# Graph attention on one core: three of eight units turned by the transposing DMA, natural row order, normalisation on VectorE

### What is the reference?

```python
hw = hidden[None, :, :] * W[:, None, :]
e = jnp.einsum('knd,md->knm', hw, hidden) + b[:, None, None]
e = jax.nn.leaky_relu(e, negative_slope=LEAKY_SLOPE)
alpha = jnp.where(adj == 1, e[0], neg)
...
alpha = jax.nn.softmax(alpha, axis=-1)
return alpha @ hidden
# and then
x = _layernorm(x + _L0_gnn_ref(x, adj, L0_gnn_W, L0_gnn_b), axis=-1)
```

### Which lines change?

TURNED goes from 2 to 3, so that the transposing DMA turns three of a tile's eight units and TensorE transposes five. Tiles hold 128 consecutive rows each: x, adj and out are addressed in natural row order, and the mask is made without a rearrangement of its columns. GpSimd keeps the power; the normalisation becomes a VectorE instruction at a lag of its own. In the last tile the turned units are mixed ahead of the last two others, not behind them. The lag of the tail's steps is written in terms of TURNED, one slot later than before.

```diff
--- before.py
+++ after.py
@@ -41,7 +41,7 @@
 FLAG_SCORE = 1e15
 FLAG_PART = 32768.0
 UNITS = 8
-TURNED = 2
+TURNED = 3
 UNITS_T = UNITS - TURNED
 EXPS = UNITS_T // 2 + TURNED % 2
 
@@ -59,9 +59,9 @@
     BLOCKS = BANK // P
     assert D == P and N == UNITS * BANK and QUARTERS * 2 == UNITS
 
-    x_rows = x_d.rearrange("(a p b) d -> p a b d", p=P, b=2)
-    adj_rows = adj_d.rearrange("(a p b) m -> b p a m", p=P, b=2)
-    out_rows = out_d.rearrange("(a p b) d -> b p a d", p=P, b=2)
+    x_rows = x_d.rearrange("(a b p) d -> p a b d", p=P, b=2)
+    adj_rows = adj_d.rearrange("(a b p) m -> b p a m", p=P, b=2)
+    out_rows = out_d.rearrange("(a b p) d -> b p a d", p=P, b=2)
 
     ctx = ExitStack()
     with ctx:
@@ -70,14 +70,6 @@
 
         def ps(name, shape, dt):
             return ctx.enter_context(nc.psum_tensor(name, shape, dt))
-
-        def in_rows(ap):
-
-            return ap.rearrange("q (a p b) -> q a b p", p=P, b=2)
-
-        def in_blocks(ap):
-
-            return ap.rearrange("q (a b p) -> q a b p", p=P, b=2)
 
         def sem(name):
             return ctx.enter_context(nc.semaphore(name))
@@ -253,6 +245,10 @@
             if k >= 0:
                 eng.wait_ge(mixed, UNITS * (k // UNITS_T) + k % UNITS_T + 1)
 
+        def is_last(tile):
+
+            return isinstance(tile, int) and tile == TILES - 1
+
         def exists(tile):
 
             return not isinstance(tile, int) or 0 <= tile < TILES
@@ -300,6 +296,7 @@
         HI_LAG = T_LAG
         LO_LAG = T_LAG + 1
         MIX_LAG = T_LAG + 2
+        NORM_LAG = MIX_LAG + 17
 
@@ -385,7 +382,7 @@
                 if not first(i, 2):
                     pool.wait_ge(masked_ready, QUARTERS * i - 2 * QUARTERS + c + 1)
                 settled(pool)
-                nc.gpsimd.tensor_scalar(in_blocks(mask[:, s, cols]), in_rows(adj[:, s, cols]), -1.0, BIG,
+                nc.gpsimd.tensor_scalar(mask[:, s, cols], adj[:, s, cols], -1.0, BIG,
                                         ALU.add, ALU.mult).then_inc(mask_ready, 1)
 
             def leaky(i, s, c):
@@ -393,16 +390,10 @@
                 pool.wait_ge(relu_ready, QUARTERS * i + c + 1)
                 nc.gpsimd.tensor_tensor(part, part, relu[:, c % 2, :], ALU.add).then_inc(leaky_ready, 1)
 
-            def normalise(i, s):
+            def deviation(i, s):
                 pool.wait_ge(eps_added, i + 1)
                 nc.gpsimd.tensor_tensor(rstd[:, s:s + 1], var_eps[:, s:s + 1], minus_half[:, :],
                                         ALU.pow).then_inc(rstd_ready, 1)
-                pool.wait_ge(rstd_ready, i + 1)
-                if not first(i, 2):
-                    pool.wait_ge(stored[s], 8 * (i - s))
-                settled(pool)
-                nc.gpsimd.tensor_scalar(normed[:, s, :], y[:, s, :], mean_var[:, s, 0:1], rstd[:, s:s + 1],
-                                        ALU.subtract, ALU.mult).then_inc(norm_ready, 1)
 
             for c in range(QUARTERS):
                 make_mask(0, 0, c)
@@ -414,7 +405,7 @@
                         if exists(i) and not first(i, HEAD) and c < QUARTERS - 1:
                             leaky(i, s, c)
                         if c == 1 and exists(i - 3):
-                            normalise(i - 3, 1 - s)
+                            deviation(i - 3, 1 - s)
                         if exists(i + 1):
                             make_mask(i + 1, 1 - s, c)
 
@@ -426,7 +417,7 @@
                 pair(j)
 
 
-            normalise(TILES - 1, 1)
+            deviation(TILES - 1, 1)
             pool.wait_ge(flag_ready, 1)
             general = pool.value_load(flag_word[0:1, 0:1], min_val=0, max_val=1)
             with pool.If(general > 0):
@@ -543,12 +534,18 @@
                     if g == TURNED and not first(i):
                         pe.wait_ge(y_ready, i)
                     mix_unit(i, g)
-                    if g == UNITS - 1:
+                    if g == UNITS - 1 and not is_last(i):
                         mix_turned(i, off % 2, 0)
+                    if is_last(i) and g == UNITS - 3:
+                        mix_turned(i, off % 2, 0)
+                    if is_last(i) and g == UNITS - 2:
+                        for n in range(1, TURNED):
+                            mix_turned(i, off % 2, n)
                 for n in range(1, TURNED):
                     off, u = back_t(j, r, MIX_LAG + UNITS + n - 1)
-                    if u == 0 and exists(2 * j + off):
-                        mix_turned(2 * j + off, off % 2, n)
+                    i = 2 * j + off
+                    if u == 0 and exists(i) and not is_last(i):
+                        mix_turned(i, off % 2, n)
 
             def mix_block(m, hi, lo, begin, end):
 
@@ -566,7 +563,8 @@
                 n = probT_slot(i, g)
                 for k in range(BLOCKS):
                     last = mix_block(g * BLOCKS + k, probT_hi[:, n, P * k:P * k + P], probT_lo[:, n, P * k:P * k + P],
-                                     g == TURNED and k == 0, False)
+                                     g == TURNED and k == 0,
+                                     is_last(i) and g == UNITS - 1 and k == BLOCKS - 1)
                 last.then_inc(mixed, 1)
 
             def mix_turned(i, s, g):
@@ -575,7 +573,7 @@
                 for k in range(BLOCKS):
                     m = g * BLOCKS + k
                     last = mix_block(m, turned[:, s, m, :], turned[:, s, TURNED * BLOCKS + m, :],
-                                     False, m == TURNED * BLOCKS - 1)
+                                     False, not is_last(i) and m == TURNED * BLOCKS - 1)
                 last.then_inc(mixed, 1)
 
             def pair(j):
@@ -732,7 +730,7 @@
             def exp_chunk(i, s, c):
 
                 cols = slice(max(HALF * c, TURNED * BANK), HALF * c + HALF)
-                if cols.start == cols.stop:
+                if cols.start >= cols.stop:
                     return
                 wait_leaky(i, c)
                 part = probs[:, s, cols]
@@ -965,7 +963,7 @@
 
             def do_tail(j, r, step):
 
-                off, u = back_0(j, r, MIX_LAG + (9, 9, 9, 10, 11, 11)[step])
+                off, u = back_0(j, r, MIX_LAG + TURNED + (7, 7, 7, 8, 9, 9)[step])
                 i = 2 * j + off
                 if u or not exists(i):
                     return
@@ -998,6 +996,19 @@
                     nc.vector.tensor_scalar(var_eps[:, s:s + 1], mean_var[:, s, 1:2], EPS, None,
                                             ALU.add).then_inc(eps_added, 1)
 
+            def do_norm(j, r):
+
+                for i, slot in ((TILES - 2, -2), (2 * j + back(r, NORM_LAG)[0], 0)):
+                    off, u = back(r, NORM_LAG + slot)
+                    if u or 2 * j + off != i or not exists(i) or (slot == 0 and i == TILES - 2):
+                        continue
+                    s = i % 2
+                    dve.wait_ge(rstd_ready, i + 1)
+                    if not first(i, 2):
+                        dve.wait_ge(stored[s], 8 * (i - s))
+                    nc.vector.tensor_scalar(normed[:, s, :], y[:, s, :], mean_var[:, s, 0:1], rstd[:, s:s + 1],
+                                            ALU.subtract, ALU.mult).then_inc(norm_ready, 1)
+
             def do_range_flags(step):
 
                 n = QUARTERS
@@ -1052,6 +1063,7 @@
                     do_tail(j, r, 2)
                     do_tail(j, r, 3)
                     do_tail(j, r, 4)
+                    do_norm(j, r)
                     do_masked(j, r)
                     do_tail(j, r, 5)
                     do_max(j, r, 1)
@@ -1103,7 +1115,7 @@
                         cols = slice(u * BANK, u * BANK + BANK)
                         alpha, a = probs[:, 0, cols], adj[:, 1, 3 * BANK:4 * BANK].bitcast(f32)
                         tmp = [adj[:, 1, n * BANK:n * BANK + BANK].bitcast(f32) for n in range(3)]
-                        own(nc.vector.tensor_copy(in_blocks(a), in_rows(adj[:, 0, cols])))
+                        own(nc.vector.tensor_copy(a, adj[:, 0, cols]))
                         own(nc.vector.tensor_scalar(tmp[0], a, 1.0, NEG, ALU.is_lt, ALU.mult))
                         own(nc.vector.tensor_scalar(tmp[1], a, float(HEADS), NEG, ALU.is_gt, ALU.mult))
                         own(nc.vector.tensor_tensor(alpha, tmp[0], tmp[1], ALU.add))
```

### Where does the old version spend its time?

The page is one execution under the profiler, slowest core; times in us unless marked ns, Lnnn a source line. Parts: engine busy times, 40 slices in busy tenths (PEclk is TensorE's granted clock), DMA queues, the critical chain, the costliest instruction groups (busy, mean ns, idle before and its releaser), DMA issues.

```text
span 477.7 us, 11280 instructions
## 1 busy us (share of the span) xinstructions
PE 447.3 (94%) x3649; PEld 325.2 (68%) x3649; DVE 431.7 (90%) x859; ACT 419.9 (88%) x559; POOL 431.2 (90%) x295
## 2 busy tenths in 40 slices
PE   7869999999999999999999999999999999999974
PEld 6346767766776776776677677667777666777663
DVE  5989999999999999999999999999999999999983
ACT  5889899999898899999888999988898998889981
POOL 1759899999999999999999999999999999999932
PEclk9999999999999999999999999999999999999998
DMA  7973736666855565665567665565647566760140
GB/s 250 409 265 133 243 94 206 226 193 209 206 156 164 204 226 190 215 200 152 168 209 194 216 219 185 158 179 207 226 183 222 181 159 176 213 223 12 44 101 16
DMA packets 78903, 88.80 MB, mean 186 GB/s; under 512 B 68352, under 2 KB 74496, under 8 KB 74496
## 3 DMA queue, kind: packets, MB, share of 16 engines
q1 hardware_dynamic: 78176, 88.09, 58.7%
q10 hardware_dynamic: 672, 0.00, 0.1%
HBM read 69.21 MB, written 2.10 MB: 149 GB/s over the span
## 4 chain that ended last, share of the span: by engine, by line
DVE 35%; issue 28%; PE 27%; ACT 5%; DMA 2%; DVEq 1%; SPq 0%; POOL 0%; POOLq 0%; ACTq 0%
DVE probs L929 16%; PE work_ps L555 9%; DVE probT_lo L878 8%; PE work_ps L557 5%; PE score_ps L489 4%; PE work_ps L535 3%; PE score_ps L498 3%; PE score_ps L490 3%; DVE y_hi L978 2%; DMA x<-in_x 2%; DVE stats L991 2%; ACT probs L739 1%; DVE max_kink L958 1%; ACT probT_hi L769 1%; ACT relu L706 1%
## 5 line engine op out<-in xcount | busy, mean ns | idle before, releaser
L394 POOL TENSOR_TENSOR probs<-probs,relu 128x1024 f32<-128x1024 f32 x93 | 219.7, 2362 | 7.8 <-ACT relu L706 7.8
L388 POOL TENSOR_SCALAR mask<-adj 128x1024 bf16<-128x1024 int32 x128 | 173.3, 1364 | 12.5 <-DMA adj<-in_adj 12.5
L555 PE MATMUL work_ps<-xparts,probT_hi 128*128 128x257 f16 x768 | 149.8, 274 | 3.5 <-DVE probT_lo L878 1.6
L769 ACT ACTIVATE probT_hi<-work_ps 128x512 f16<-128x512 f32 x192 | 113.8, 593 | 39.7 <-PE work_ps L535 33.6
L706 ACT ACTIVATE relu<-probs,relu_bias 128x1024 f32<-128x1024 f32 x124 | 141.9, 1144 | 0.0
L557 PE MATMUL work_ps<-xparts,probT_lo 128*128 128x129 f16 x768 | 139.3, 218 | 0.0
L878 DVE SCALAR_TENSOR_TENSOR probT_lo<-work_ps,probT_hi 128x512 f16<-128x512 f32 x192 | 130.7, 681 | 2.7 <-ACT probT_hi L769 2.2
L535 PEld LDWEIGHTS work_ps<-ident,probs 128*128 128x128 f32 x768 | 95.0, 140 | 35.2 <-issue 0.3
L929 DVE CUSTOM_DVE_ANT_0 probs<-score_ps,mask,chunk_max 128x1024 f32<-128x1024 f32 x93 | 118.6, 1275 | 0.3 <-PE score_ps L498 0.3
L535 PE MATMUL work_ps<-ident,probs 128*128 128x128 f32 x768 | 114.9, 273 | 0.0
L739 ACT ACTIVATE probs<-probs,shift 128x1024 f32<-128x1024 f32 x96 | 110.0, 1146 | 0.0
(11 more groups left out here) (75 smaller groups left out, 371.2 us busy)
## 6 DMA issues: line engine op xcount, KB each, us to landing
adj<-in_adj SPq DMA_DIRECT2D x30, 2048.0 KB, 7.4
adj<-in_adj SPq DMA_DIRECT2D x4, 1024.0 KB, 12.9
x<-in_x SPq DMA_DIRECT2D x4, 512.0 KB, 8.5
out<-normed SPq DMA_DIRECT2D x32, 64.0 KB, 1.6
turned<-turn SPq DMA_TRANSPOSE x32, 3.7
w_col<-in_L_gnn_W ACTq DMA_DIRECT2D x1, 2.0 KB, 4.5
b_all<-in_L_gnn_b ACTq DMA_DIRECT2D x1, 2.0 KB, 6.6
```

What stands on the lines that cost most here:

```text
L388: nc.gpsimd.tensor_scalar(in_blocks(mask[:, s, cols]), in_rows(adj[:, s, cols]), -1.0, BIG, ALU.add, ALU.mult).then_inc(mask_ready, 1)
L394: nc.gpsimd.tensor_tensor(part, part, relu[:, c % 2, :], ALU.add).then_inc(leaky_ready, 1)
L555: nc.tensor.matmul(mixed_ps[:, 0:2 * D + 1], hi, xparts[:, m, 0:2 * D + 1], start=begin, stop=False, skip_group_check=True)
L769: nc.scalar.activation(out, trans_ps[:, bank(i, g), :], ACT.Copy, scale=PROB_SCALE).then_inc(high_ready, 1)
```

### How fast was the old version?

| | |
|---|---|
| time, median of 3 | 479.9 us (479.61 to 480.02) |
| the profiled execution's own time | 479.63 us |
| its span in the profile | 477.7 us |
| granted TensorE clock, mean | 0.996 |
| TensorE matmul busy | 447.3 us (94%) |
| VectorE busy | 431.7 us (90%) |
| GpSimd busy | 431.2 us (90%) |
| ScalarE busy | 419.9 us (88%) |
| chain that ended last | DVE 35%, issue 28%, PE 27%, ACT 5%, DMA 2% |

### What was expected?

It took GpSimd to pace the loop, VectorE close behind and then setting the pace: 13.9 less 0.80 plus 0.25 is 13.35 us, saving 0.55 us per tile, 17 us over 31 tiles, so 463 us, range 452 to 476.

### Did it help?

Change in run time: +4.1%.

The changed kernel takes 499.35 us (median of 4 runs, 498.81 to 500.07) against 479.96 us: slower, ratio 1.0406, 95% interval 1.0388 to 1.0424. The profiled execution's span is 498.3 us against 477.7 us.

The account below looks back on a forecast made before the run.

Parts of the forecast that it names:

- GpSimd paces the tile: Tile loop before the change: GpSimd sets the 13.9 us; without the normalisation its share falls 1.07 us to about 12.8.
- VectorE then sets the pace by its sum of work: Tile loop after the change: 13.9 less 0.80 idle plus 0.25 gives 13.35 us, if the last mix comes in time.
- ScalarE's added exponential: ScalarE, per tile: a 512-column exponential replaces half of a 1,024-column one; its 1.27 us of idle time absorbs it.
- The price of the normalisation: VectorE, per tile: the normalisation costs between 0.15 and 0.35 us, taken as 0.25, from its 128x1 and 128x128 operations.
- The strongest way to the other side: VectorE-TensorE loop paces, last mix's wait stays, normalisation adds 0.25 us to 31 tiles: 488 us; chance of slower 0.10.
- the ends gain and lose little: Kernel's ends: normalisation no longer hops engines, but a third turned unit lengthens the pipeline and x arrives in 512-byte pieces.
- The gain expected of fewer transposes: TensorE, per tile: four of 24 transposes go, weight loads 140 ns each, 0.56 us; may bring the last mix in time.

### Why was the prediction wrong?

The main cause of the measured 19.4 us is the normalisation on VectorE. It stands in a ring of dependences that sets the tile: ScalarE's work up to the third turned unit's high part, VectorE's from there to y, TensorE's mix and transposes, and ScalarE again. With the normalisation alone back on GpSimd the kernel takes 476.83 us, not 499.35: 0.70 us less for each tile of the loop, 2.9 us less at the end. The other parts bring what is left: natural rows alone cost 1.8 us (481.58 against 479.80 us), the third turned unit with the last tile's new order gains 4.8 us (481.58 to 476.83 us). Together, 22.5 + 1.8 - 4.8 = 19.5 us. These shares hold in this order only: with the normalisation on VectorE, the third turned unit costs 4.5 us (494.81 us with two turned units, 499.35 with three).

- **That GpSimd paces the tile was wrong.** It was read from a timeline in which GpSimd had no gap. With natural rows alone its masks got shorter and it idled 0.65 us per tile, and the tile went from 13.96 to 13.94 us. In the waits of the kernel before, from 100 to 420 us, no other engine waits for GpSimd. GpSimd was full, but what set the tile before was a run of VectorE without a gap (241.84 to 251.82 us in the trace, 10.0 us) and TensorE's scores and mixes after it (to 255.84 us, 4.0 us), for which VectorE waited in its turn. GpSimd had a hand in it all the same: VectorE's leaky sum in this run took 1.93 us beside two of its masks, and 1.22 us in the changed kernel. The timeline of the kernel before:

```profile
241.84 0.17 DVE L975 RECIPROCAL inv_sum<-work_ps 128x1 f32<-128x1 f32 x1 [0.81 <-PE work_ps L557]
...
247.80 3.21 POOL L388 TENSOR_SCALAR mask<-adj 128x1024 bf16<-128x1024 int32 x2
...
248.09 1.93 DVE L942 TENSOR_TENSOR probs<-probs,relu 128x1024 f32<-128x1024 f32 x1
...
251.88 0.39 PE L489 MATMUL score_ps<-xT_hi,xwT_hi 128*128 128x512 f16 x1 [0.35 <-DVE chunk_max L929]
...
255.84 0.17 DVE L975 RECIPROCAL inv_sum<-work_ps 128x1 f32<-128x1 f32 x1 [0.86 <-PE work_ps L557]
```

- **That VectorE then sets the pace by its sum of work, 13.9 less 0.80 of idle time plus 0.25, was the step that failed.** Idle time was taken off as if another order of work could always fill it. The 0.80 us of waiting for the last mix did go, but 1.1 us of waiting for ScalarE's turned units came in its place. Nor were fewer transposes needed for it: with two turned units and the normalisation on VectorE that wait is gone too (0.2 us in 320 us), and the tile takes 14.27 us. ScalarE's added exponential was put at nothing against its idle time; ScalarE's unbroken work is now 8.13 us of the ring (what the exponential alone costs was not measured). What counts is the longest ring: it is 13.66 us without the normalisation and 14.35 us with it. The place shows it: one slot earlier, in VectorE's wait, the same instruction costs the tile nothing (477.99 us, 13.66 us per tile).
- **The price of the normalisation, 0.25 us, was mis-sized.** Bounded by instructions that read PSUM or one column, it came to 0.15 to 0.35 us. Alone it does take 0.34 us, and 0.28 us in the ring. In the loop it takes 0.79 us, because GpSimd works on a mask at that moment: where GpSimd was made to wait for it, it took 0.34 us, and the kernel 488.16 us.
- **The strongest way to the other side, 488 us from a loop between VectorE and TensorE with the normalisation added, had the right kind of mechanism.** The normalisation does lengthen a loop, but the loop runs through ScalarE too, the wait for the last mix is not part of it, and the addition is 0.70 us.
- **That the ends gain and lose little was wrong.** They hold 9.4 of the 20.6 us by which the span grew. The second tile's reciprocal comes 6.3 us later: 2.5 us with natural rows alone, 5.5 us with natural rows and three turned units, the normalisation on GpSimd. The end, expected to gain from the normalisation's move, is 3.2 us longer, and only 0.3 us longer with the normalisation on GpSimd.
- **The gain expected of fewer transposes can be there, though small.** Without the normalisation on VectorE, a tile with three turned units takes 0.28 us less than one with two (13.66 against 13.94 us). That the transposes bring it is not shown: VectorE's leaky sum is shorter as well, 1.47 against 1.80 us.

That the ring's parts add up to the tile is read from the trace; that the normalisation sits in it is shown by taking it out and by moving it. The 2.9 us that the changed kernel loses at its end against the one with the normalisation on GpSimd are measured but not taken apart. An estimate: TensorE ran 3.00 us there at a granted clock of 0.50, work of 1.5 us at 1.00; in the profiled execution with the normalisation on GpSimd the clock did not fall there.

### What carries over to other kernels?

When all engines are 88 to 94% busy, follow the waits from engine to engine until they come back to where they started, and price a moved instruction by whether it stands in that ring, not by the idle time of the engine that receives it. Put the instruction ahead of a wait in the same program: here one slot, with GpSimd's power a chunk earlier to be ready for it, was worth 21.4 us (499.35 to 477.99 us). A helper engine without a gap need not be the pace-setter; a run that gives it slack shows it. It can still lengthen another engine's instruction in the ring.

### What did the runs show of the hardware?

VectorE's normalisation, one float32 SBUF input and SBUF output, ended 0.09 us after the GpSimd instruction that was running when it started: at 252.18 us in the changed kernel, with the mask ending at 252.09 (251.04 and 1.05), and at 255.69 us in the kernel that has it a slot earlier, where GpSimd's row is this:

```profile
253.25 2.35 POOL L391 TENSOR_TENSOR probs<-probs,relu 128x1024 f32<-128x1024 f32 x1
```

It ended at 255.60 us. VectorE's leaky sum with two SBUF inputs behaves alike: in the kernel before it took 1.93 us beside two masks (1.88 us on average), in the changed kernel, where GpSimd idles for most of that time, 1.22 us:

```profile
243.47 1.22 DVE L940 TENSOR_TENSOR probs<-probs,relu 128x1024 f32<-128x1024 f32 x1
...
244.36 2.54 POOL L391 TENSOR_TENSOR probs<-probs,relu 128x1024 f32<-128x1024 f32 x1 [2.29 <-ACT relu L704]
```

The Trainium skill, "SBUF — State Buffer", section "Who interferes with whom", says that a tensor_scalar in a two-port mode takes the port pair that VectorE shares with GpSimd, that whoever issues first holds it for the whole instruction while the other blocks fully, and that a VectorE instruction with two SBUF inputs contends with GpSimd's reads. The traces agree with both: 0.79 and 0.98 us beside GpSimd against 0.34 us without for the normalisation, 1.93 against 1.22 us for the leaky sum. No row shows in which mode the normalisation ran.

In the changed kernel's drain, the end of the span in which no new tile starts, TensorE's clock fell. A row of its timeline, and its windows (length, busy times, then granted clock, DMA share, GB/s):

```profile
486.52 0.28 PE L552 MATMUL work_ps<-xparts,turned 128*128 128x257 f16 x1 [2.06 <-DMA turned<-turn]
...
486.00:487.00 1.00, 0.48 (x5) 0.45 (x6) 0.00 (x0) 0.00 (x0) 0.00 (x0) 0.91 0.25 66
487.00:490.00 3.00, 3.00 (x20) 2.38 (x19) 0.00 (x0) 0.00 (x0) 0.00 (x0) 0.50 0.00 0
490.00:492.00 2.00, 1.70 (x19) 1.34 (x16) 0.23 (x2) 0.00 (x0) 0.00 (x0) 0.94 0.03 8
```

TensorE had waited 2.06 us for the last tile's turning DMA, which now comes ahead of its last two other units; then it ran at 0.50, 1.2 GHz, for 3 us. With the normalisation on GpSimd it waited 1.87 us at the same place, and its clock stayed at 1.00, 2.4 GHz; a row of that kernel's timeline and one window:

```profile
464.60 0.28 PE L558 MATMUL work_ps<-xparts,turned 128*128 128x257 f16 x1 [1.87 <-DMA turned<-turn]
...
466.00:468.00 2.00, 2.00 (x26) 1.76 (x24) 0.00 (x0) 0.00 (x0) 0.00 (x0) 1.00 0.00 0
```
